# Sorted rows scattered to DRAM and turned by VectorE, in place of gathered rows turned by TensorE

**Profiler page.** The page is one execution under the profiler, slowest core; times in us unless marked ns, Lnnn a source line. Parts: engine busy times, 40 slices in busy tenths (PEclk is TensorE's granted clock), DMA queues, the critical chain, the costliest instruction groups (busy, mean ns, idle before and its releaser), DMA issues.

```text
span 350.9 us, 7040 instructions
## 1 busy us (share of the span) xinstructions
PE 332.0 (95%) x2554; PEld 235.1 (67%) x2554; DVE 239.4 (68%) x475; ACT 190.5 (54%) x428; POOL 98.4 (28%) x114
## 2 busy tenths in 40 slices
PE   6999989999999998999799899999999999999995
PEld 4988756677777755867689789788544444444453
DVE  2885789655489637748975469980556777778486
ACT  2356765525576476466777454302246777777510
POOL 3600400000001311226584140004446865522000
PEclk9899999999999999999999999999999999999999
DMA  7985499986422227018032471799834463321483
GB/s 228 401 336 177 180 370 404 412 282 197 156 99 90 92 91 290 40 45 346 2 121 92 150 270 32 297 375 398 326 104 164 166 205 133 119 96 62 157 323 120
DMA packets 17185, 69.70 MB, mean 199 GB/s; under 512 B 2816, under 2 KB 3328, under 8 KB 14592
## 3 DMA queue, kind: packets, MB, share of 16 engines
q1 hardware_dynamic: 12768, 56.93, 43.2%
q0 software_dynamic: 3520, 11.54, 9.3%
q10 hardware_dynamic: 864, 0.79, 0.7%
HBM read 61.91 MB, written 7.34 MB: 197 GB/s over the span
## 4 chain that ended last, share of the span: by engine, by line
PE 71%; DVE 15%; ACT 7%; issue 4%; DMA 2%; DVEq 0%; POOL 0%; ACTq 0%
PE bank L2068 10%; PE bank L2100 10%; PE bank L1923 8%; PE bank L1606 8%; PE bank L1608 8%; PE bank L1607 8%; PE bank L2037 3%; PE bank L1815 2%; DVE res L1583 2%; DMA raw<-in_wkT 2%; PE bank L1867 2%; PE bank L1772 2%; DVE cT L1296 1%; PE bank L1762 1%; PE bank L2079 1%
## 5 line engine op out<-in xcount | busy, mean ns | idle before, releaser
L1923 PE MATMUL bank<-ring,wT 128*128 128x384 f32 x128 | 44.0, 487 | 0.7 <-ACT wT L898 0.7
L2068 PE MATMUL bank<-WX,xsT 128*32 128x256 f32 (+1 forms) x256 | 36.4, 380 | 0.0
L2100 PE MATMUL bank<-WX,hsT 128*32 128x512 f32 (+1 forms) x128 | 36.2, 595 | 0.0
L692 POOL DMA_INDIRECT xs<-x_rows,from_row x20 | 22.1, 1108 | 48.9 <-DVE to_row L1250 25.2
L1296 DVE TENSOR_TENSOR cT<-ring_T,cT 128x512 fp32r<-128x512 f32 x45 | 30.0, 710 | 6.5 <-ACT cT L756 6.5
L1923 PEld LDWEIGHTS bank<-ring,wT 128*128 128x128 f32 x128 | 23.6, 190 | 14.2 <-ACT wT L898 0.9
L1530 DVE COPY copy<-WX 128x1024 f32 x32 | 21.1, 703 | 13.1 <-PE bank L2100 5.9
L2068 PEld LDWEIGHTS bank<-WX,xsT 128*32 128x32 f32 x256 | 17.1, 110 | 18.8 <-issue 8.4
L756 ACT CAST cT<-ring_T 128x512 fp32r<-128x512 f32 x48 | 27.0, 619 | 4.6 <-PE bank L1608 4.5
L2068 PE MATMUL bank<-copy,xsT 128*32 128x256 f32 x384 | 29.3, 380 | 0.0
L2100 PE MATMUL bank<-copy,hsT 128*32 128x512 f32 x192 | 29.1, 595 | 0.0
(11 more groups left out here) (296 smaller groups left out, 883.4 us busy)
## 6 DMA issues: line engine op xcount, KB each, us to landing
WX<-in_experts SPq DMA_DIRECT2D x16, 1024.0 KB, 6.9
ring_T<-in_ctxT SPq DMA_DIRECT2D x16, 768.0 KB, 7.3
ring<-in_ctx SPq DMA_DIRECT2D x16, 768.0 KB, 5.1
WX<-y_rows SPq DMA_DIRECT2D x4, 1024.0 KB, 8.1
raw<-in_experts SPq DMA_DIRECT2D x3, 1024.0 KB, 5.0
raw<-in_wqT SPq DMA_DIRECT2D x4, 256.0 KB, 5.7
res<-in_x SPq DMA_DIRECT2D x4, 256.0 KB, 8.1
raw<-in_woT SPq DMA_DIRECT2D x1, 1024.0 KB, 5.8
```

What stands on the lines that cost most here:

```text
L692: nc.gpsimd.indirect_dma_start(out=xs[:, s % NXS, :], out_offset=None, in_=x_rows, in_offset=bass.IndirectOffsetOnAxis(ap=from_row[:, s:s ...
L1923: last = mm(bank[B_O][:, 0:TD], wT[:, g % 2, k * P:(k + 1) * P], ring[:, g % RING, k, :], start=(c == 0 and k == 0), stop=(c == NCH - 1 an ...
L2068: last = mm(bank[B_H[g % 2]][q * SLOT:(q + 1) * SLOT, 0:IC * P], xsT[:, g % 2, c * P + q * SLOT:c * P + (q + 1) * SLOT], w, start=c == 0, ...
L2100: last = mm(bank[B_Y[g % 2]][q * SLOT:(q + 1) * SLOT, :], hsT[:, g % 2, m * P + q * SLOT:m * P + (q + 1) * SLOT], w, start=m == 0, stop=m ...
```

**Old kernel.**

| | us |
|---|---|
| median of 3 runs (lowest to highest) | 352.87 (352.58 to 354.71) |
| span of the profiled execution | 350.9 |
| TensorE busy | 332.0 (95%) |
| VectorE busy | 239.4 (68%) |
| ScalarE busy | 190.5 (54%) |
| GpSimd busy | 98.4 (28%) |
| L2037, turns of the rows, 80 on TensorE | 12.3 |
| L1506, copies of the turned rows, 20 on VectorE | 13.1 |
| L692, gathers, 20 on GpSimd | 22.1 |
| from the issue of a gather to its landing, median (longest) | 3.8 (8.9) |

**Computes.**

```python
def relu2(x):
    return jnp.square(jax.nn.relu(x))
topk_idx, topk_w = _router(x2, gate_w, bias_e)          # 4 of 16 experts for each token
combine = jnp.zeros((T, N_EXPERTS)).at[rows, topk_idx].add(topk_w)
def body(acc, inp):
    wu, wd, cw = inp                                     # up 256x512, down 512x256
    y = relu2(x2 @ wu.T) @ wd.T
    return (acc + cw[:, None] * y, None)
routed, _ = jax.lax.scan(body, jnp.zeros_like(x2), (up_w, down_w, combine.T))
shared = relu2(x2 @ shared_up.T) @ shared_down.T
x = x + routed + shared
```

**Patch.** Each token row is scattered four times, once for each of its experts, to its sorted position in a new DRAM tensor `x_sorted`, which is filled with zeros earlier. Positions are known before the index columns, so the rows of blocks 0 and 1, read back from `x_rows` into `held`, are scattered first; those of blocks 2 and 3 follow the gathers of groups 0 to 3. Those four groups are still gathered and turned by TensorE. For groups 4 to 19, SyncE loads pairs of groups, each quarter of the features on its own band of 32 partitions, and VectorE's block transpose turns them from SBUF to SBUF. The features of the routed up weights are reordered on the host to fit (feature 4p + j on partition p). The zero tiles for the last groups are written ahead of the first result scatter.

```diff
+                if 0 <= (i := g - 2 * RING_T - 1) < FILLS:
+                    sp.wait_ge(numbers, 2)
+                    rows = slice((GS + 2 * i) * P, (GS + 2 * i + 2) * P)
+                    sp.dma_start(x_sorted[rows, :].rearrange("(p n) (h d) -> p (n h) d", p=P, d=BLANK),
+                                 blank[:].unsqueeze(1).to_broadcast([P, 4, BLANK])).then_inc(filled_out, 16)
...
+            for b in range(2):
+                sp.wait_ge(rows_out[b], 16)
+                sp.dma_start(held[:, b, :], x_rows[tok(b), :]).then_inc(x_in[b], 16)
...
             sp.wait_ge(idx_ok, 1)
+            sp.wait_ge(sorted_out[0], 16 * 2 * TOP_K)
             load_routed(7)
             sp.wait_ge(up_mm, IC * NSH)
             load_routed(13)
             sp.wait_ge(acc_mm, FIRST + 1)
             load_routed(15)
+            def load_pair(s):
+                if s < GS + NXS:
+                    sp.wait_ge(xsT_mm, s - NXS + 2)
+                else:
+                    sp.wait_ge(xsT_ok, s - NXS + 2)
+                src = x_sorted[s * P:(s + 2) * P, :].rearrange("(n r) (g d) -> g r n d", r=SLOT, g=NQ)
+                for g in range(NQ):
+                    dst = xs[g * SLOT:(g + 1) * SLOT, s % NXS:s % NXS + 2, :].rearrange("r s (q d) -> r (s q) d", q=NQ)
+                    sp.dma_start(dst, src[g]).then_inc(pair_in[s // 2 % 2], 16)
+            for h in range(2):
+                sp.wait_ge(sorted_out[h], 16 * 2 * TOP_K)
+            load_pair(GS)
+            load_pair(GS + 2)
             sp.wait_ge(zeros_out, 16 * NL)
...
+            for s in range(GS + NXS, NG, 2):
+                load_pair(s)
...
+            def sort_rows(b, rows):
+                for k in range(TOP_K):
+                    n = k * NB + b
+                    nc.gpsimd.indirect_dma_start(
+                        out=x_sorted, out_offset=bass.IndirectOffsetOnAxis(ap=pos_int[:, n:n + 1], axis=0),
+                        in_=rows, in_offset=None,
+                    ).then_inc(sorted_out[b // 2], 16)
...
+            pool.wait_ge(cnt_ok, 2)
+            pool.wait_ge(filled_out, 16 * FILLS)
+            for b in range(2):
+                pool.wait_ge(x_in[b], 16 * 2)
+                sort_rows(b, held[:, b, :])
             for b in range(NB):
                 pool.wait_ge(rows_out[b], 16)
             pool.wait_ge(idx_ok, 1)
             pool.wait_ge(u_lo_pool, 1)
-            for s in range(NXS):
+            for s in range(GS):
                 gather_rows(s)
+            for b in range(2, NB):
+                sort_rows(b, xn[:, norm_no["last", b] % 2, :])
+            pool.wait_ge(sorted_out[1], 16 * 2 * TOP_K)
...
             def group_rows(g):
-                dve.wait_ge(xsT_mm, g + 1)
                 if g >= 2:
                     dve.wait_ge(hs_up, g - 1)
-                V_.tensor_copy(xsT[:, g % 2, :], bank[B_XT[g % 2]][:]).then_inc(xsT_ok, 1)
+                if g < GS:
+                    dve.wait_ge(xsT_mm, g + 1)
+                    V_.tensor_copy(xsT[:, g % 2, :].rearrange("p (q j r) -> p j q r", q=NQ, j=DC),
+                                   bank[B_XT[g % 2]][:].rearrange("p (j q r) -> p j q r", q=NQ, j=DC)).then_inc(xsT_ok, 1)
+                else:
+                    dve.wait_ge(pair_in[g // 2 % 2], 16 * NQ * ((g - GS) // NXS + 1))
+                    V_.transpose(xsT[:, g % 2, :], xs[:, g % NXS, :].rearrange("p (q k j) -> p q j k", q=NQ, j=DC)).then_inc(xsT_ok, 1)
...
-                if g + 2 < NG:
+                if g + 2 < GS:
                     group_rows_T(g + 2)
-                else:
+                elif g + 2 == NG:
                     last_shared(0)
                 group_hidden_T(g)
                 group_hidden_T(g + 1)
-                if g + 3 < NG:
+                if g + 3 < GS:
                     group_rows_T(g + 3)
-                else:
+                elif g + 2 == NG:
                     last_shared(1)
```

More of the change, by code:

```diff
@@ L199, in layer_program @@
         onorm = at("onorm", [P, TD], uw_at + 4 * 3 * HALF)
+        FILLS, BLANK = (NG - GS) // 2, 2 * P
+        blank = at("blank", [P, BLANK], uw_at + 4 * (3 * D + 2 * P))
+        held = at("held", [P, 2, D], qk_at + 8192)
         cqn = at("cqn", [P, 2 * P], uw_at + 4 * (3 * HALF + TD))
@@ L275, in layer_program @@
         slot_expert = at("slot_expert", [P, ND], gate_at, I32)
+        pos_int = at("pos_int", [P, NK], gate_at + 4 * ND, I32)
         group_row = at("group_row", [P, NG], hrd_at)
@@ L296, in layer_program @@
         pos4, row4, group4, cw4 = (small(n, [P, NK]) for n in ("pos4", "row4", "group4", "cw4"))
-        pos_int, row_int = (small(n, [P, NK], I32) for n in ("pos_int", "row_int"))
+        row_int = small("row_int", [P, NK], I32)
         r_c = at("r_c", [P, NB * NE * (NE + 1)], raw_at)
@@ L316, in layer_program @@
         x_rows = nc.dram_tensor("x_rows", (T, D), F32, kind="Internal").ap()
+        x_sorted = nc.dram_tensor("x_sorted", (NG * P, D), F32, kind="Internal").ap()
         y_rows = nc.dram_tensor("y_rows", (T * TOP_K + NG * P, D), F32, kind="Internal").ap()
@@ L348, in layer_program @@
             "up_mm", "relu_ok", "sq_ok", "g_ok", "acc_mm", "base_ok", "y_out"))
-        y_ok = [sem(f"y_ok{b}") for b in range(NB)]
+        y_ok = sem("y_ok")
+        pair_in = [sem("pair_in0"), sem("pair_in1")]
         rows_out = [sem(f"rows_out{b}") for b in range(NB)]
@@ L360, in layer_program @@
         u_lo_pool, d3_in = sem("u_lo_pool"), sem("d3_in")
+        filled_out = sem("filled_out")
+        sorted_out = [sem("sorted_out0"), sem("sorted_out1")]
         zeros_out, token_ok, ylo_ok, end_mm = (sem(n) for n in ("zeros_out", "token_ok", "ylo_ok", "end_mm"))
@@ L533, in _ @@
                 load_routed(e)
+            sp.wait_ge(filled_out, 16 * FILLS)
             for e in range(FIRST):
@@ L568, in _ @@
             for b in range(NB):
-                sp.wait_ge(y_ok[b], 1)
+                sp.wait_ge(y_ok, b + 1)
                 sp.dma_start(out[b], res[:, b, :]).then_inc(y_out, 16)
@@ L621, in _ @@
                                         ALU.subtract).then_inc(cTlo_pool, 1)
+            pool.wait_ge(m_mm, DC)
+            nc.gpsimd.memset(blank[:], 0.0).then_inc(numbers, 1)
             def inverse_root_2(b):
@@ L687, in _ @@
             nc.gpsimd.tensor_tensor(u_part(NSH - 1, 1), raw[:, 1, 0:HALF], f32(u_part(NSH - 1, 0)), ALU.subtract).then_inc(u_lo_pool, 1)
+            def sort_rows(b, rows):
[5 more added lines that the diff above has]
+                    ).then_inc(sorted_out[b // 2], 16)
             def gather_rows(s):
-                if s >= NXS:
-                    pool.wait_ge(xsT_mm, s - NXS + 1)
                 nc.gpsimd.indirect_dma_start(
-                    out=xs[:, s % NXS, :], out_offset=None, in_=x_rows,
+                    out=xs[:, s, :], out_offset=None, in_=x_rows,
                     in_offset=bass.IndirectOffsetOnAxis(ap=from_row[:, s:s + 1], axis=0),
-                ).then_inc(xs_in[s % NXS], 16)
+                ).then_inc(xs_in[s], 16)
             def scatter_rows(s):
@@ L719, in clear_rows @@
                 ).then_inc(zeros_out, 16)
[L721 to L728, removed]
+            for s in range(NG - NL):
+                if s < NL:
+                    clear_rows(NG - NL + s)
                 scatter_rows(s)
@@ L1202, in rows_of_groups @@
                 dve.wait_ge(cnt_mm, 1)
-                dve.wait_ge(numbers, 2)
+                dve.wait_ge(numbers, 3)
                 link(V_.tensor_tensor(r_more[:], counts.unsqueeze(2).to_broadcast([P, NE, MORE]),
@@ L1218, in rows_of_groups @@
                 by_place(pos4, r_pos)
-                link(V_.tensor_copy(pos_int[:], pos4[:]))
+                V_.tensor_copy(pos_int[:], pos4[:]).then_inc(cnt_ok, 1)
+                dve.wait_ge(cnt_ok, 2)
                 link(V_.tensor_scalar(row_int[:], pos_int[:], P - 1, None, ALU.bitwise_and))
@@ L1546, in tokens_of @@
                 i = g - (NG - NL)
-                dve.wait_ge(xsT_mm, NG - NXS + i + 1)
+                dve.wait_ge(xsT_ok, NG - NXS + i + 1)
                 V_.tensor_scalar(of_token[:, i, :], token_no[:], s_token[:, i:i + 1], None, ALU.is_equal).then_inc(token_ok, 1)
@@ L1586, in add_last @@
                 dve.wait_ge(end_mm, b + 1)
-                V_.tensor_tensor(res[:, b, :], res[:, b, :], bank[B_END[b]][:], ALU.add).then_inc(y_ok[b], 1)
+                V_.tensor_tensor(res[:, b, :], res[:, b, :], bank[B_END[b]][:], ALU.add).then_inc(y_ok, 1)
             results_lo(NG - 2)
@@ L2036, in group_rows_T @@
                 for c in range(DC):
-                    last = nc.tensor.transpose(bank[B_XT[g % 2]][:, c * P:(c + 1) * P], xs[:, g % NXS, c * P:(c + 1) * P], ident[:])
+                    last = nc.tensor.transpose(bank[B_XT[g % 2]][:, c * P:(c + 1) * P],
+                                               xs[:, g % NXS, :].rearrange("p (k j) -> p j k", j=DC)[:, c, :], ident[:])
                 last.then_inc(xsT_mm, 1)
@@ L2068, in group_up @@
```

(9 more changed lines are left out.)

**Forecast.** The prediction took TensorE to bound the stage of the groups: 352.9 us, less 4.4 for turns of rows removed, plus 3.5 for a stall at the head, gives 352.0 us, with a range of 346.5 to 357.5.

**Outcome.** New time over old: 1.0070, so slower.

The changed kernel takes 356.44 us (median; 354.42 to 357.04) against 352.87 us before: ratio 1.0070 over seven runs of each kernel, 95% interval 1.0047 to 1.0093, some 2.5 us. Its profiled execution has a span of 353.6 us, against 350.9 us.

The account below looks back on a forecast made before the run.

Parts of the forecast that it names:

- the stage is bound by TensorE: Stage of the groups: TensorE sets the time; taking two turns of rows out of eight pairs saves at most 8.3 us.
- ScalarE hides part of the gain: Groups 4 to 19: Relu and square delay the down matmuls, leaving about 0.55 us per pair, 4.4 us in all.
- The gap between up and down matmuls: In one pair, up matmuls end at 293.31; down matmuls would start near 294.2, not at 294.79.
- taken as even with the copy out of PSUM: VectorE, groups 4 to 19: trading a copy for a transpose neither gains nor loses time.
- the DMA engines at the head are the place of the loss: Head of the stage: DMA engines already run full, so sixteen scatters add 4.2 MB, 10 us at that rate.
- about 10 - 2.6 - 4 = 3.5 us, once: Before groups 1 to 3: TensorE stalls once for 10 us of scatters, less 2.6 for dropped gathers and 4 of slack.
- 4 us of slack: Head of the stage: the last experts can land some 4 us later before TensorE stalls.
- The way to slower that the prediction named: Start of group 0: gathers queue behind eight scatters, TensorE waits there and for experts, some 10 us, giving 358 us.

**Why the prediction was wrong.**

The main cause of the slowdown: sixteen scatters of 256 KB each run while the last experts and the first gathers are being loaded, on DMA engines that were full already. With these scatters left out, and everything else of the change kept, the kernel takes 350.17 us (ratio 0.9898 to the kernel before); with them it takes 356.44 us (1.0070). They cost 6.1 us, give or take 1.3, and the rest of the change gains 3.6 us. The prediction said 352.0 us, 0.9 us faster; measured was 2.5 us slower by the ratio. The median lies inside the range of 346.5 to 357.5 us, but on the other side of the kernel before.

- Right, with some luck in the working: the stage is bound by TensorE, and ScalarE hides part of the gain. Taking 8.3 us of turns (transposes of the rows) off TensorE was forecast to give 4.4 us, because Relu and square on ScalarE then stand between the up and the down matmuls of a pair of groups. From the up matmuls of group 2 to those of group 18 the trace shows 69.70 us before and 65.92 us after, 3.78 us for the eight pairs. The gap between up and down matmuls was forecast to fall from 1.48 to some 0.89 us. Over the eight pairs it fell from a mean of 1.64 to 1.08 us: the working left out the turn of the hidden units, 0.42 us between Relu and square, and read the time before from a pair with one of the shorter gaps, and the two misses nearly cancel. Seven pairs gain 0.3 to 0.7 us; the one that starts at 277.77 us took 8.89 us where its neighbours took 8.1 to 8.3, and why is open.
- Right in effect, wrong in size: VectorE's block transpose was taken as even with the copy out of PSUM that it replaces. It takes 1181 ns against 685 ns, but a kernel with a plain copy of 421 ns in its place took 356.08 us (ratio 1.0078, against 1.0070 with the transpose), so it is off the path.
- Right: the DMA engines at the head are the place of the loss. They moved 413 to 426 GB/s from 242 to 258 us, where before they had fallen to 119 GB/s from 254 to 258. Transfers of different engines delay each other there: with GpSimd's scatters the last of three experts that SyncE loads from about 230 us on lands after 13.4 us, without them after 8.9, and a load of an expert that does not wait for the scatters makes GpSimd's gather land after 11.28 us in place of 8.63. The Trainium skill, page "DMA: Bandwidth & Descriptors", section "Issuing engines are not separate DMA queues", says that transfers started by different engines run on the same 16 DMA engines and interleave. The trace agrees.
- Wrong, and the step that failed: the stall of TensorE at the head, "about 10 - 2.6 - 4 = 3.5 us, once" (the time of the added bytes, less that of gathers that fall away, less slack). It gave 4 us of slack, for which no row was read, to everything that has to land, and let TensorE wait once. Up to the up matmuls of group 2 the head lost 5.89 us, in two waits. The weights of expert 7, which the second group of rows (group 1) needs, had no such slack: in the kernel before they had landed at 245.2 us, some 3 us before group 1 needs them, and their load, placed behind the landing of eight scatters, now lands at 254.1; TensorE waits 2.80 us for it. The gather of the rows of the first group (group 0) had none at all: with the scatters left out, where its timing is as before the change, TensorE's weight load waits 0.2 us for it. It is now issued 1.6 us later (238.27 - 197.37 = 40.90 us after the last sums of self-attention start; before it was 236.12 - 196.80 = 39.32), behind eight scatters at 1.3 us each on GpSimd, and takes about 1.1 us longer to land than in the kernel without scatters (8.6 against 7.5); TensorE waits 2.4 us for it.
- The way to slower that the prediction named was this one: the first gathers behind eight scatters, and then the experts, 10 us in all. It came to 5.9; what was wrong was to keep it as the exception and not as the likeliest case, when the order of the issues in the diff already said that both would be behind the scatters.

Bytes or order? Both together, as two edits show, alone and combined. With full scatters, moving expert 7 ahead of them returns nothing (1.0098 against 1.0070, within their intervals): the same bytes are due, and the gather waits in its place. With scatters of half the bytes, the ratio is 1.0017 with expert 7 behind them and 0.9946 with it ahead. With none, it is 0.9898. Of the 6.1 us, then, half the bytes alone return 1.9 us, the order alone none, and the two together 4.4 us; these differences are good to about 1.5 us each. The last 1.7 us, between 0.9946 and 0.9898, go with a wait of 1.5 us for the gather of group 0, which lands nearly as fast as without scatters but is issued behind eight of them. What gathers ahead of the scatters would give is not shown, as no run had that order.

**What to carry to other kernels.**

Before adding transfers to a stretch, list what must land in it and by when, one row for each, with issue and landing from the trace: slack is a property of each load, not of the stretch, and one that is waited for already has none. Where the DMA engines are full, a new order only chooses who waits; take bytes out first, and then the order pays. And when work is taken off the busiest engine, look for what ran under its cover: here, with Relu and square on ScalarE in the way, 3.8 of 8.3 us came through.

**What the runs showed of the hardware.**

- The granted TensorE clock fell to half behind some of TensorE's waits for transfers. With the load of expert 7 moved ahead, TensorE waited 5.1 us for the gather and then showed a clock of 0.50 (the lower of its two levels, 1.2 of 2.4 GHz) from 249 to 252 us; four turns took 1.13 us in place of 0.75, and the matmuls 0.43 us in place of 0.23. It fell behind a wait of 3.2 us with scatters of half the bytes, and behind one of 2.7 us with the copy in place of the transpose. In the profiled execution of the changed kernel it stayed at 1.00 through waits of 2.4 and 2.8 us. The clock does not make the slowdown, as both kernels have executions with more and with less of it. Where the mean granted clock is 0.992 or more, the median is 352.75 us before the change (23 executions, timed beside the experiments) and 354.87 us after it (2); where it is 0.988 or less, 354.37 us (13) and 356.69 us (4). That is 2.1 to 2.3 us at either level.
- The block transpose of a 128x512 float32 tile took 1118 to 1266 ns (mean 1181), a plain copy of the same tile 421 ns in the mean. The transpose reads one element in four here (a step of 16 bytes), and no run tells whether the step or the transpose takes the time beyond the copy's. The Trainium skill, page "Vector Engine (DVE) Microarchitecture Reference", section "The reshape front-end and per-opcode configuration", says that a transpose sustains one element per cycle and lane; with the 0.96 GHz of the page "VectorE: DVE Perf Modes", section "Specifications", that is an estimate of 533 ns for 512 elements. The transposes of this trace took 2.2 times that.
- Of the first eight scatters the second took 2.14 us on GpSimd to issue, the others 0.96 to 1.07. It ran from 228.13 to 230.27, beside a tensor operation of 2.29 us on VectorE that began at 227.11. It took 2.13 or 2.14 us too with expert 7 moved ahead, with half the bytes and with the copy. No run moves one without the other, so why is open.
